# Another order of the four query tiles' work in the first attention's step

## The chip, the cores and the metric

One core of a Trainium2 chip runs the whole program. The metric is the device time of one execution in microseconds (us). The kernel before takes 1942.56 us (median of three runs, 1938.8 to 1943.24).

Engines are named as in the profile: PE is TensorE (matmuls; PEld its weight loads), DVE is VectorE, ACT is ScalarE, POOL is GpSimd, SP is SyncE, which here only issues DMA transfers. Each engine works through its own list of instructions in order and waits at semaphores for the others.

## The reference

One decoder layer on x, 8 sequences of 128 tokens with 512 channels, in float32:

```
x = x + attention(layernorm(x))      # 32 heads of 128, 8 key/value heads, 512 cached keys + 128 new ones
x = x + cross_attention(layernorm(x), ctx)   # 32 heads, position bias, mask
x = x + ffn(layernorm(x))            # 512 -> 2048 -> 512, gelu
```

The change is in the first line. Its core, with `b` and `l` running over all 1024 tokens:

```
q = rope(x @ wq.T);  k = rope(x @ wk.T);  v = x @ wv.T
k_full = concat(k_cache[block_idx], k[0]);  v_full = concat(v_cache[block_idx], v[0])
scores = einsum('bhld,bhtd->bhlt', q, k_full) / sqrt(128)
out = einsum('bhlt,bhtd->bhld', softmax(scores), v_full)
return out @ wo.T
```

## The kernel before

**Three passes for each product.** PE multiplies in a reduced format, so every operand is kept as a pair, a rounded `_hi` and the remainder `_lo`, and each product is hi*hi + hi*lo + lo*hi (`mm3`, lines 1327 to 1331). ACT makes the `_hi` by a copy, DVE or POOL the `_lo` by a subtraction.

**A step is half a head.** The first attention has 64 units, `UNITS`: for each of 32 heads two halves of 512 tokens, each of four query tiles j = 0..3 of 128 tokens. One split copy of K and one of V serve four units; the next K is made in steps n = 1 modulo 4, the next V in steps n = 3 modulo 4, so that every odd step makes one of the two. The loop `a_step` is written five times, once for each engine, and step n works on several units at once:

- unit n+1: scores, row maximum, exponential and transpose of its four tiles. Scores of tile j go to `S_bank[j % 2]` (two banks), so tile j waits until the exponential of tile j-2 has read the bank. PE makes the scores (`scores`, L1409), DVE the negated maximum (`maxes`, L959), ACT the exponential into `prob[:, j % 2]` (`exps`, L610), DVE transposes it in blocks of 32 into `probT` (`turn`, L967). The fourth tile's transpose stands at the start of the next step.
- unit n: SP moves `probT` by 16 transfers into `pT_lo` (`a_turn`, L284), once its fourth transpose is done. 
- unit n-1: ACT rounds the five key tiles t of what has arrived to `pT_hi` (`prob_hi`, L551), POOL makes the rest `pT_lo` (L460), and PE multiplies them with V into `O_bank` (`pv`). After the last key tile ACT and DVE take the result out as `oT_hi` (`out_hi`, L551) and `oT_lo` (`out_lo`, L972), in the step after.
- unit n-2: PE multiplies each of its four tiles by the output weights into `W_bank[j % 2]` (`head_out`, which for tile 0 waits for `oT_lo`), and DVE divides by the row sum and adds to `xacc` (`accumulate`, L978).
- unit n+2: PE makes its queries in `M_bank` (`queries`, in two halves of six matmuls), ACT rounds them (`q_hi`, L551), DVE makes `q_lo` (L1043).

**The rest of ACT's list.** In even steps ACT also rounds the query weights and output weights of a head to come (`wq_split`, `raw_split`), for which POOL makes the low parts at the end of the same step. In odd steps it makes `K_hi` or `V_hi` last, and DVE makes `K_lo` (L947) or `V_lo` (L953) last.

**The order on each engine is written out by hand.** PE's step before (S scores of a tile, Q a half of the queries, O an output product, V a key tile's product):

```
S0 Q01 S1 O0 V0 Q23 S2 V1 V2 O1 S3 V3 O2 O3 V4
```

DVE's order before: transpose 3, add 2 of unit n-3, max 0, `oT_lo`, add 3 of unit n-3, reciprocal, transpose 0, max 1, add 0, transpose 1, max 2, `q_lo`, transpose 2, add 1, max 3. So adds 2 and 3 of a unit stand a step later than adds 0 and 1.

Of the kernel before, what the change touches and what calls it, by code (L numbers as in the profile page):

```python
# [9 lines left out]
ALU = mybir.AluOpType  # L10
# [8 lines left out]
NH, NKV = 32, 8  # L19
# [8 lines left out]
UNITS = 2 * NH  # L28
# [6 lines left out]
def decoder_layer(nc, x, ctxT, mask, fcos, fsin, wq, wk, wv, wo, kc, vc, bidx,  # L35
# [3 lines left out]
    with ExitStack() as ctx:  # L39
# [23 lines left out]
        rinv = sb(ctx, "rinv", [P, 4, 4])  # L63
# [9 lines left out]
        with ExitStack() as ph:  # L73
# [4 lines left out]
            q_hi, q_lo = pair(ph, "q", [P, 2, HALF])  # L78
# [116 lines left out]
        W_bank = [bank[:, 4 + i, :] for i in range(2)]  # L195
# [48 lines left out]
        def _(sp):  # L244
# [41 lines left out]

            def a_load(it, u):
                h, hp = it * 4 + u // 2, (u // 2) % 2
                if u % 2 == 0 and (not isinstance(h, int) or h + 3 < NH):
                    sp.wait_ge(a["rot"], h + 2)  # L290
                    sp.dma_start(wq_raw[:, (hp + 1) % 2],
                                 wq[bass.ds(h + 3, 1)].rearrange("a p c n -> (a p) c n"))\
                      .then_inc(s_wqraw[(hp + 1) % 2], 16)
                if u % 2 and (not isinstance(h, int) or h + 2 < NH):
                    sp.wait_ge(a["wohi"], h + 1)
                    sp.wait_ge(a["wolo"], h + 1)
                    sp.dma_start(wo_raw[:, hp], wo[bass.ds(h + 2, 1)].rearrange("a p n -> (a p) n"))\
                      .then_inc(s_woraw[hp], 16)
# [78 lines left out]
            for n in range(FUNITS):  # L377
                k, ch = n % 2, n % NF
# [168 lines left out]
        def _(act):  # L547
# [102 lines left out]
            def a_step(it, u):  # L650
# [16 lines left out]
                for j in range(4):  # L667
                    for t_ in ((0, 1), (2,), (3, 4), ())[j]:
                        prob_hi(t_)
                    if j == 2 and more2:  # L670
                        act.wait_ge(a["q"], n + 3)
                        copy(q_hi[:, k], M_bank).then_inc(a["qhi"], 1)
                    if more1:
                        exps(n + 1, u + 1, j)
                    if j == 2 and k == 0:
# [181 lines left out]
        def _(dve):  # L857
# [151 lines left out]
            def a_step(it, u):  # L1009
# [3 lines left out]
                here, outs = (not static or n < UNITS), (not static or n > 1)  # L1013
                late = not static or n > 2

                def add(m, j):

                    accumulate(a, n - m, (u + 4 - m) % 4, (u - m) % 2, j, W_bank[j % 2], None)

                if here:  # L1020
                    turn(n, it, u, 3)
                if late:
                    add(3, 2)
                if more1:
                    maxes(n + 1, 1 - k, 0)
                if outs:
                    out_lo(n - 1)
                if late:
                    add(3, 3)
                if here:  # L1030
                    v.reciprocal(rinv[:, u % 4, :], rowsum[:, u % 4, :]).then_inc(a["rinv"], 1)
                if more1:
                    turn(n + 1, it, u + 1, 0)
                    maxes(n + 1, 1 - k, 1)
                if outs:
                    dve.wait_ge(a["rinv"], n - 1)
                    add(2, 0)
                if more1:
                    turn(n + 1, it, u + 1, 1)
                    maxes(n + 1, 1 - k, 2)  # L1040
                if more2:
                    dve.wait_ge(a["qhi"], n + 3)
                    v.tensor_tensor(q_lo[:, k], M_bank, q_hi[:, k], ALU.subtract).then_inc(a["qlo"], 1)  # L1043
                if more1:
                    turn(n + 1, it, u + 1, 2)
                if outs:
                    add(2, 1)
                if more1:
                    maxes(n + 1, 1 - k, 3)
                if u % 2 == 1 and (not static or n // 4 + 1 < UNITS // 4):  # L1050
# [14 lines left out]
            dve.wait_ge(a["rinv"], UNITS)  # L1065
            for i in (2, 3):
                accumulate(a, UNITS - 2, (UNITS - 2) % 4, UNITS % 2, i, W_bank[i % 2], None)
            dve.wait_ge(a["y"], LAST1 - 4)
# [255 lines left out]
        def _(pe):  # L1324
# [138 lines left out]
            def a_step(it, u):  # L1463
# [4 lines left out]
                values_, outs = (not static or n > 0), (not static or n > 1)  # L1468

                def S(j):  # L1470
                    if more1:
# [5 lines left out]
                        scores(n + 1, 1 - k, ((u + 1) // 4) % 2, j)  # L1477

                def Q(*chunks):
                    if more2:  # L1480
                        queries(n + 2, h + 1, ((u + 2) // 2) % 2, k, chunks)

                def O(j):
                    if outs:
                        head_out(n - 2, h - 1, ((u - 2) // 2) % 2, j, W_bank[j % 2])

                def V(*tiles):
                    if values_:
                        for t_ in tiles:
                            pv(n - 1, it, u - 1, t_)  # L1490

                S(0)
                Q(0, 1)
                S(1)
                O(0)
                V(0)
                Q(2, 3)
                S(2)
                V(1, 2)
                O(1)  # L1500
                S(3)
                V(3)
                O(2)
                O(3)
                V(4)

# [299 lines left out]
```

## Time and profile before

| | |
|---|---|
| median of three runs | 1942.56 us |
| the profiled execution's own time | 1942.56 us |
| its span, first to last instruction | 1940.8 us |
| PE busy | 1890.5 us, 97% |
| PEld busy | 1625.5 us, 84% |
| DVE busy | 1347.5 us, 69% |
| ACT busy | 1030.7 us, 53% |
| POOL busy | 963.3 us, 50% |
| mean granted clock of TensorE | 0.993 |

The step's loop fills the span from about 60 us to 850 us; what follows is the cross attention and the feed-forward stage. Busy shares say little here, since all engines follow one another through the same step. What is to be read is the timeline of one pair of steps (an even and an odd one, since the lists of ACT, DVE, POOL and SP alternate), where the same pattern comes again after every pair. In a timeline a row's first number is when the instruction started, the second how long it took, and the square brackets tell how long its engine stood idle before it and who released it. On DVE and ACT a following instruction can start a little before the one ahead has ended.

### The profile page before, as it was taken

The page shows a single profiled execution, that of the slowest core. Times are in us where ns is not written, and L with a number is a line of the kernel's source. Part 1 is how long each engine was busy: PE and PEld are TensorE (multiplying, and loading weights), DVE is VectorE, ACT ScalarE, POOL GpSimd, SP SyncE. Part 2 cuts the span into 40 slices and gives each one's busy share as a digit, 9 for nine tenths or more (in the row PEclk, how much of TensorE's full clock was granted, in tenths as well). Part 3 has the DMA queues.
Part 4 walks back from the last instruction along what each step waited for, and adds up shares of the span by engine and source line. Part 5 has one row for each costly group of instructions (what it writes and reads, how often), then busy time and mean ns, then how long its engine had stood idle before and what let it go on. Part 6 is the DMA issues. An engine that isn't in the chain of part 4 may idle for free.

```text
span 1940.8 us, 31760 instructions
## 1 busy us (share of the span) xinstructions
PE 1890.5 (97%) x10146; PEld 1625.5 (84%) x10146; DVE 1347.5 (69%) x2177; ACT 1030.7 (53%) x2265; POOL 963.3 (50%) x771
## 2 busy tenths in 40 slices
PE   8899999999999999998999999999999999999998
PEld 6788888888888888876888888888888888888887
DVE  7788888888888888867666666666667666667132
ACT  4666666666666666655444444444444444446444
POOL 3777777777777777772332332323233223214643
PEclk9999999999999999998999999999999999999999
DMA  7555444445445444551111111011111011002232
GB/s 253 129 126 123 122 122 122 120 122 122 123 124 123 122 121 121 153 136 50 47 34 41 46 46 46 24 39 46 46 46 46 28 46 46 25 23 87 92 115 80
DMA packets 98361, 169.03 MB, mean 87 GB/s; under 512 B 24834, under 2 KB 31106, under 8 KB 97794
## 3 DMA queue, kind: packets, MB, share of 16 engines
q1 hardware_dynamic: 98306, 168.33, 31.9%
q8 instruction: 31, 0.51, 0.1%
q14 instruction: 24, 0.20, 0.0%
HBM read 82.26 MB, written 2.10 MB: 43 GB/s over the span
## 4 chain that ended last, share of the span: by engine, by line
PE 80%; DVE 10%; issue 5%; ACT 3%; SPq 1%; POOL 0%; DMA 0%; DVEq 0%; ACTq 0%
PE bank L1329 22%; PE bank L1330 21%; PE bank L1331 21%; PE bank L1409 7%; DVE negmax L959 4%; DVE xacc L978 2%; PE bank L1552 2%; PE bank L1553 2%; PE bank L1597 2%; PE bank L1598 2%; PE bank L1607 1%; DVE probT L967 1%; ACT prob L610 1%; DVE oT_lo L972 1%; PE bank L1399 1%
## 5 line engine op out<-in xcount | busy, mean ns | idle before, releaser
L460 POOL TENSOR_TENSOR pT_lo<-pT_lo,pT_hi 128x512 fp32r<-128x512 f32 x320 | 407.4, 1297 | 190.2 <-ACT pT_hi L551 190.2
L978 DVE SCALAR_TENSOR_TENSOR xacc<-bank,rinv,xacc 128x512 f32<-128x512 f32 x504 | 363.8, 733 | 5.0 <-PE bank L1331 5.0
L610 ACT ACTIVATE prob<-bank,negmax 128x640 f32<-128x640 f32 x256 | 203.8, 796 | 273.0 <-DVE negmax L959 272.6
L967 DVE STREAM_TRANSPOSE probT<-prob 128x640 f32<-128x640 f32 x256 | 214.4, 838 | 82.4 <-ACT prob L610 82.3
L959 DVE TENSOR_REDUCE negmax<-bank 128x1 f32<-128x640 f32 x256 | 206.8, 808 | 21.1 <-PE bank L1409 14.9
L443 POOL TENSOR_TENSOR xwo_lo<-xwo_raw,xwo_hi 128x512 fp32r<-128x512 f32 x32 | 41.4, 1292 | 332.7 <-ACT xwo_hi L551 332.7
L551 ACT ACTIVATE pT_hi<-pT_lo 128x512 fp32r<-128x512 f32 x320 | 185.8, 622 | 7.3 <-DMA pT_lo<-probT 7.3
L443 POOL TENSOR_TENSOR xwq_lo<-xwq_raw,xwq_hi 128x512 fp32r<-128x512 f32 x32 | 41.4, 1293 | 285.2 <-ACT xwq_hi L551 285.2
L719 ACT ACTIVATE xprob<-xscore,negmax 128x128 f32<-128x128 f32 x256 | 99.5, 392 | 91.9 <-DVE negmax L1151 91.9
L1329 PE MATMUL bank<-wx_hi,cT_hi 128*128 128x256 f32 x512 | 142.1, 278 | 1.1 <-DVE xk L1087 1.1
L1331 PE MATMUL bank<-wx_hi,cT_lo 128*128 128x256 f32 x512 | 141.9, 277 | 0.0
L1330 PE MATMUL bank<-wx_lo,cT_hi 128*128 128x256 f32 x512 | 141.8, 277 | 0.0
L1329 PE MATMUL bank<-wo_hi,oT_hi 128*128 128x512 f32 x256 | 104.8, 409 | 28.2 <-DVE oT_lo L972 23.2
L443 POOL TENSOR_TENSOR w_lo<-w_raw,w_hi 128x512 fp32r<-128x512 f32 x64 | 84.4, 1322 | 93.6 <-ACT w_hi L551 93.4
L1329 PE MATMUL bank<-pT_hi,V_hi 128*128 128x512 f32 x320 | 126.1, 394 | 4.3 <-POOL pT_lo L460 4.3
L1330 PE MATMUL bank<-pT_lo,V_hi 128*128 128x512 f32 x320 | 126.0, 394 | 0.0
L1331 PE MATMUL bank<-pT_hi,V_lo 128*128 128x512 f32 x320 | 124.7, 390 | 0.0
L551 ACT ACTIVATE xV_hi<-bank 128x512 fp32r<-128x512 f32 x64 | 38.2, 597 | 159.5 <-PE bank L1331 159.5
L1409 PE MATMUL bank<-K_hi,q_hi 128*128 128x320 f32 x512 | 116.9, 309 | 4.2 <-ACT prob L610 4.2
L1196 DVE TENSOR_TENSOR xq_lo<-bank,xq_hi 128x512 fp32r<-128x512 f32 x62 | 42.9, 692 | 108.2 <-ACT xq_hi L551 108.2
L1409 PEld LDWEIGHTS bank<-K_hi,q_hi 128*128 128x128 f32 x512 | 96.1, 189 | 25.7 <-ACT prob L610 3.3
L1409 PE MATMUL bank<-K_hi,q_lo 128*128 128x320 f32 x512 | 117.2, 310 | 0.0
(197 smaller groups left out, 5591.5 us busy)
## 6 DMA issues: line engine op xcount, KB each, us to landing
pT_lo<-probT SPq DMA_DIRECT2D x1024, 80.0 KB, 2.1
w_raw<-in_w SPq DMA_DIRECT2D x64, 256.0 KB, 2.8
wx_raw<-in_wq SPq DMA_DIRECT2D x32, 256.0 KB, 2.7
wo_raw<-in_wo SPq DMA_DIRECT2D x32, 256.0 KB, 2.7
wx_raw<-in_xwv SPq DMA_DIRECT2D x16, 512.0 KB, 3.2
xwk_raw<-in_xwk SPq DMA_DIRECT2D x32, 256.0 KB, 3.2
xwq_raw<-in_xwq SPq DMA_DIRECT2D x32, 256.0 KB, 3.1
xwo_raw<-in_xwo SPq DMA_DIRECT2D x32, 256.0 KB, 2.6
```

Of the source, the lines that this page charges most:

```text
L443: g.tensor_tensor(dst, raw, hi, ALU.subtract).then_inc(lo_sem, 1)
L460: g.tensor_tensor(tile, tile.bitcast(F32), four(pT_hi[:, j, :]), ALU.subtract).then_inc(a["pTlo"], 1)
L551: return s.activation(dst, src, ACT.Copy)
L610: s.activation(prob[:, i % 2, :].rearrange("p (a t) -> p a t", a=2), S_bank[i % 2], ACT.Exp, bias=negmax[:, u % 2, i:i + 1], scale=1.0, ac ...
L719: s.activation(xprob[:, slot, i, :], xscore[:, slot, i, :], ACT.Exp, bias=negmax[:, slot, i:i + 1], scale=1.0, accum_out=rowsum[:, slot, i ...
L959: v.tensor_reduce(negmax[:, slot, i:i + 1], S_bank[i % 2], mybir.AxisListType.XY, ALU.max, negate=True).then_inc(a["max"], 1)
L967: v.transpose(probT[:, u % 2, :, :, i * 32:(i + 1) * 32], prob[:, i % 2, :].rearrange("p (t j n) -> p j t n", j=4, n=32)).then_inc(a["turn ...
L978: v.scalar_tensor_tensor(xacc[:, 4 * half + i, :], M, rinv[:, k, i:i + 1], xacc[:, 4 * half + i, :], ALU.mult, ALU.add).then_inc(sems["y"], 1)
L1329: t.matmul(dst, w[0], m[0], start=start, stop=False)
L1330: t.matmul(dst, w[0], m[1], start=False, stop=False)
L1331: return t.matmul(dst, w[1], m[0], start=False, stop=stop)
L1409: last = t.matmul(S_bank[i % 2][:, hf, :], w[:, k, cols], K[m][:, ks, hf * TH:(hf + 1) * TH], start=(j == 0), stop=(j == 2))
```

## The change

The four tiles' work is put in one repeating form on each engine. Nothing is computed otherwise, and the number of matmuls, copies, maxima and adds stays what it was.

- PE: S0 Q01 O0 / S1 Q23 O1 V0 / S2 O2 V1 V2 / S3 O3 V3 V4. All four output products of a unit now stand one behind each of the scores.
- ACT: `pT_hi` tiles 0 | 1 | 2, 3 | 4 ahead of the exponentials 0 | 1 | 2 | 3 (before 0, 1 | 2 | 3, 4 | none), and `q_hi` behind exponential 1 (before: ahead of exponential 2 and behind tiles 3, 4).
- DVE: `oT_lo` directly behind transpose 3; then for each tile max, add, transpose; `q_lo` behind max 1 and ahead of add 1 (before: behind max 2). Adds 2 and 3 are in the same step as adds 0 and 1, so the two that stood behind the loop go.
- SP: the load of the next output weights (`wo_raw`) is issued in even steps, behind the load of the query weights, and not in odd steps; it waits for `wo_hi` and `wo_lo` of the current head as before.

```diff
--- before.py
+++ after.py
@@ -285,13 +285,15 @@
                                      probT[i * 32:(i + 1) * 32, u % 2, j]).then_inc(s_pT[u % 2], 16)
 
             def a_load(it, u):
+                if u % 2:
+                    return
                 h, hp = it * 4 + u // 2, (u // 2) % 2
-                if u % 2 == 0 and (not isinstance(h, int) or h + 3 < NH):
+                if not isinstance(h, int) or h + 3 < NH:
                     sp.wait_ge(a["rot"], h + 2)
                     sp.dma_start(wq_raw[:, (hp + 1) % 2],
                                  wq[bass.ds(h + 3, 1)].rearrange("a p c n -> (a p) c n"))\
                       .then_inc(s_wqraw[(hp + 1) % 2], 16)
-                if u % 2 and (not isinstance(h, int) or h + 2 < NH):
+                if not isinstance(h, int) or h + 2 < NH:
                     sp.wait_ge(a["wohi"], h + 1)
                     sp.wait_ge(a["wolo"], h + 1)
                     sp.dma_start(wo_raw[:, hp], wo[bass.ds(h + 2, 1)].rearrange("a p n -> (a p) n"))\
@@ -665,13 +667,13 @@
                 if not static or n > 1:
                     out_hi(n - 2)
                 for j in range(4):
-                    for t_ in ((0, 1), (2,), (3, 4), ())[j]:
+                    for t_ in ((0,), (1,), (2, 3), (4,))[j]:
                         prob_hi(t_)
-                    if j == 2 and more2:
+                    if more1:
+                        exps(n + 1, u + 1, j)
+                    if j == 1 and more2:
                         act.wait_ge(a["q"], n + 3)
                         copy(q_hi[:, k], M_bank).then_inc(a["qhi"], 1)
-                    if more1:
-                        exps(n + 1, u + 1, j)
                     if j == 2 and k == 0:
                         if not static or h + 2 < NH:
                             wq_split(h + 2, hp)
@@ -1011,42 +1013,24 @@
                 static = isinstance(n, int)
                 more1, more2 = (not static or n + 1 < UNITS), (not static or n + 2 < UNITS)
                 here, outs = (not static or n < UNITS), (not static or n > 1)
-                late = not static or n > 2
-
-                def add(m, j):
-
-                    accumulate(a, n - m, (u + 4 - m) % 4, (u - m) % 2, j, W_bank[j % 2], None)
-
                 if here:
                     turn(n, it, u, 3)
-                if late:
-                    add(3, 2)
-                if more1:
-                    maxes(n + 1, 1 - k, 0)
                 if outs:
                     out_lo(n - 1)
-                if late:
-                    add(3, 3)
                 if here:
                     v.reciprocal(rinv[:, u % 4, :], rowsum[:, u % 4, :]).then_inc(a["rinv"], 1)
-                if more1:
-                    turn(n + 1, it, u + 1, 0)
-                    maxes(n + 1, 1 - k, 1)
-                if outs:
-                    dve.wait_ge(a["rinv"], n - 1)
-                    add(2, 0)
-                if more1:
-                    turn(n + 1, it, u + 1, 1)
-                    maxes(n + 1, 1 - k, 2)
-                if more2:
-                    dve.wait_ge(a["qhi"], n + 3)
-                    v.tensor_tensor(q_lo[:, k], M_bank, q_hi[:, k], ALU.subtract).then_inc(a["qlo"], 1)
-                if more1:
-                    turn(n + 1, it, u + 1, 2)
-                if outs:
-                    add(2, 1)
-                if more1:
-                    maxes(n + 1, 1 - k, 3)
+                for j in range(4):
+                    if more1:
+                        maxes(n + 1, 1 - k, j)
+                    if j == 1 and more2:
+                        dve.wait_ge(a["qhi"], n + 3)
+                        v.tensor_tensor(q_lo[:, k], M_bank, q_hi[:, k], ALU.subtract).then_inc(a["qlo"], 1)
+                    if outs:
+                        if j == 0:
+                            dve.wait_ge(a["rinv"], n - 1)
+                        accumulate(a, n - 2, (u + 2) % 4, k, j, W_bank[j % 2], None)
+                    if more1 and j < 3:
+                        turn(n + 1, it, u + 1, j)
                 if u % 2 == 1 and (not static or n // 4 + 1 < UNITS // 4):
                     pair_ = (it + (u // 4 + 1) // 2, (u // 4 + 1) % 2, it * 2 + u // 4 + 2)
                     last_ = static and n // 4 + 2 == UNITS // 4
@@ -1063,8 +1047,6 @@
             for u in range(1, 9):
                 a_step(7, u)
             dve.wait_ge(a["rinv"], UNITS)
-            for i in (2, 3):
-                accumulate(a, UNITS - 2, (UNITS - 2) % 4, UNITS % 2, i, W_bank[i % 2], None)
             dve.wait_ge(a["y"], LAST1 - 4)
             ln_stats(0)
             out_lo(UNITS)
@@ -1466,8 +1448,7 @@
                 static = isinstance(n, int)
                 more1, more2 = (not static or n + 1 < UNITS), (not static or n + 2 < UNITS)
                 values_, outs = (not static or n > 0), (not static or n > 1)
-
-                def S(j):
+                for j in range(4):
                     if more1:
                         if j == 0:
                             pe.wait_ge(a["qlo"], n + 2)
@@ -1475,34 +1456,13 @@
                                 pe.wait_ge(a["Klo"], it * 2 + u // 4 + 2)
                         pe.wait_ge(a["exp"], 4 * n + 4 + j - 1)
                         scores(n + 1, 1 - k, ((u + 1) // 4) % 2, j)
-
-                def Q(*chunks):
-                    if more2:
-                        queries(n + 2, h + 1, ((u + 2) // 2) % 2, k, chunks)
-
-                def O(j):
+                    if more2 and j < 2:
+                        queries(n + 2, h + 1, ((u + 2) // 2) % 2, k, (2 * j, 2 * j + 1))
                     if outs:
                         head_out(n - 2, h - 1, ((u - 2) // 2) % 2, j, W_bank[j % 2])
-
-                def V(*tiles):
                     if values_:
-                        for t_ in tiles:
+                        for t_ in ((), (0,), (1, 2), (3, 4))[j]:
                             pv(n - 1, it, u - 1, t_)
-
-                S(0)
-                Q(0, 1)
-                S(1)
-                O(0)
-                V(0)
-                Q(2, 3)
-                S(2)
-                V(1, 2)
-                O(1)
-                S(3)
-                V(3)
-                O(2)
-                O(3)
-                V(4)
 
             for u in range(9):
                 a_step(0, u)
```

DVE, in an even step of the loop, from the transpose of tile 0 (L967) on, before:

```order
L967 STREAM_TRANSPOSE probT<-prob 128x20x32
L958 REGISTER_ALU
L959 TENSOR_REDUCE negmax<-bank 128x1
L977 ISA
L978 SCALAR_TENSOR_TENSOR xacc<-bank,rinv,xacc 128x512
L967 STREAM_TRANSPOSE probT<-prob 128x20x32
L958 REGISTER_ALU
L959 TENSOR_REDUCE negmax<-bank 128x1
L1042 REGISTER_ALU
L1043 TENSOR_TENSOR q_lo<-bank,q_hi 128x512
L967 STREAM_TRANSPOSE probT<-prob 128x20x32
```

The same stretch in the changed kernel, where the transpose is L969, the maximum L961, the add L980 and `q_lo` L1027:

```order
L969 STREAM_TRANSPOSE probT<-prob 128x20x32
L960 REGISTER_ALU
L961 TENSOR_REDUCE negmax<-bank 128x1
L1026 REGISTER_ALU
L1027 TENSOR_TENSOR q_lo<-bank,q_hi 128x512
L979 REGISTER_ALU
L980 SCALAR_TENSOR_TENSOR xacc<-bank,rinv,xacc 128x512
L969 STREAM_TRANSPOSE probT<-prob 128x20x32
L960 REGISTER_ALU
L961 TENSOR_REDUCE negmax<-bank 128x1
```

`q_lo` has moved from behind the maximum of tile 2 to behind the maximum of tile 1, ahead of the add and of the transpose of tile 1.

ACT, in an even step, from the exponential of tile 1 (L610) on, before:

```order
L610 ACTIVATE prob,rowsum<-bank,negmax 128x640
L551 ACTIVATE pT_hi<-pT_lo 128x512 x2
L671 REGISTER_ALU
L551 ACTIVATE q_hi<-bank 128x512
L607 REGISTER_ALU
L610 ACTIVATE prob,rowsum<-bank,negmax 128x640
L592 REGISTER_ALU
L551 ACTIVATE wx_hi<-wq_rot 128x512
L551 ACTIVATE wo_hi<-wo_raw 128x512
L607 REGISTER_ALU
L610 ACTIVATE prob,rowsum<-bank,negmax 128x640
```

The same stretch in the changed kernel, where the exponential is L612:

```order
L612 ACTIVATE prob,rowsum<-bank,negmax 128x640
L675 REGISTER_ALU
L553 ACTIVATE q_hi<-bank 128x512
L553 ACTIVATE pT_hi<-pT_lo 128x512 x2
L609 REGISTER_ALU
L612 ACTIVATE prob,rowsum<-bank,negmax 128x640
L594 REGISTER_ALU
L553 ACTIVATE wx_hi<-wq_rot 128x512
L598 ISA
L553 ACTIVATE wo_hi<-wo_raw 128x512
L553 ACTIVATE pT_hi<-pT_lo 128x512
```

`pT_hi` before the exponential of tile 2 was tiles 3 and 4 and is now tiles 2 and 3; tile 4 stands alone behind the two weight copies, ahead of the exponential of tile 3.

## Rows read from the trace of the kernel before

**Rows 1.** the waits, whole span; columns: engine line waited for, us in total, times, longest us

```profile
PE bank L1329 <- DVE oT_lo L972: 23.2, 31, 2.5
```

**Rows 2.** the timeline of PE in a pair of steps; columns: start us, us, instruction, idle before it

```profile
406.68 0.49 PE L1329 MATMUL bank<-wo_hi,oT_hi 128*128 128x512 f32 x1 [0.57 <-DVE oT_lo L972]
...
416.09 0.45 PE L1409 MATMUL bank<-K_hi,q_hi 128*128 128x320 f32 x2
...
416.96 0.39 PE L1329 MATMUL bank<-xT_hi,wx_hi 128*128 128x512 f32 x1
...
418.35 0.45 PE L1409 MATMUL bank<-K_hi,q_hi 128*128 128x320 f32 x2
...
421.97 0.45 PE L1409 MATMUL bank<-K_hi,q_hi 128*128 128x320 f32 x2
...
432.42 0.49 PE L1329 MATMUL bank<-wo_hi,oT_hi 128*128 128x512 f32 x1 [0.59 <-DVE oT_lo L972]
```

**Rows 3.** the same timeline, DVE

```profile
417.16 0.82 DVE L959 TENSOR_REDUCE negmax<-bank 128x1 f32<-128x640 f32 x1
...
419.98 0.79 DVE L959 TENSOR_REDUCE negmax<-bank 128x1 f32<-128x640 f32 x1
...
423.04 0.82 DVE L959 TENSOR_REDUCE negmax<-bank 128x1 f32<-128x640 f32 x1 [0.48 <-PE bank L1409]
...
424.82 0.85 DVE L967 STREAM_TRANSPOSE probT<-prob 128x640 f32<-128x640 f32 x1 [0.35 <-ACT prob L610]
...
425.59 0.71 DVE L978 SCALAR_TENSOR_TENSOR xacc<-bank,rinv,xacc 128x512 f32<-128x512 f32 x1
...
426.22 0.81 DVE L959 TENSOR_REDUCE negmax<-bank 128x1 f32<-128x640 f32 x1
...
428.74 0.83 DVE L947 TENSOR_TENSOR K_lo<-K_all,K_hi 128x640 fp32r<-128x640 f32 x1 [1.72 <-ACT K_hi L551]
...
429.49 0.84 DVE L967 STREAM_TRANSPOSE probT<-prob 128x640 f32<-128x640 f32 x1
...
431.61 0.68 DVE L972 TENSOR_TENSOR oT_lo<-bank,oT_hi 128x512 fp32r<-128x512 f32 x1
```

**Rows 4.** the same timeline, ACT

```profile
416.78 1.15 ACT L551 ACTIVATE pT_hi<-pT_lo 128x512 fp32r<-128x512 f32 x2
...
418.10 0.80 ACT L610 ACTIVATE prob<-bank,negmax 128x640 f32<-128x640 f32 x1 [0.17 <-DVE negmax L959]
...
420.80 0.80 ACT L610 ACTIVATE prob<-bank,negmax 128x640 f32<-128x640 f32 x1 [1.29 <-DVE negmax L959]
...
423.90 0.80 ACT L610 ACTIVATE prob<-bank,negmax 128x640 f32<-128x640 f32 x1 [0.69 <-DVE negmax L959]
...
427.06 0.80 ACT L610 ACTIVATE prob<-bank,negmax 128x640 f32<-128x640 f32 x1 [2.27 <-DVE negmax L959]
...
427.85 0.73 ACT L551 ACTIVATE K_hi<-K_all 128x640 fp32r x1
```

**Rows 5.** page, part 5; behind the bar: busy us, mean ns of one, idle before

```profile
L551 ACT ACTIVATE pT_hi<-pT_lo 128x512 fp32r<-128x512 f32 x320 | 185.8, 622 | 7.3 <-DMA pT_lo<-probT 7.3
```

**Rows 6.** the same timeline, POOL

```profile
417.48 3.81 POOL L460 TENSOR_TENSOR pT_lo<-pT_lo,pT_hi 128x512 fp32r<-128x512 f32 x3 [1.99 <-ACT pT_hi L551]
```

**Rows 7.** timeline of ACT and DVE where the attention loop ends

```profile
854.38 0.58 ACT L551 ACTIVATE oT_hi<-bank 128x512 fp32r<-128x512 f32 x1
...
854.99 0.69 DVE L972 TENSOR_TENSOR oT_lo<-bank,oT_hi 128x512 fp32r<-128x512 f32 x1 [0.90 <-ACT oT_hi L551]
```

**Rows 8.** the same timeline of the pair, SP: the issue of one step's turned tiles

```profile
416.42 10.02 SPq L284 DMA_DIRECT2D pT_lo<-probT  x16
```

**Rows 9.** page, part 6; columns: issues, KB each, median us to landing

```profile
pT_lo<-probT SPq DMA_DIRECT2D x1024, 80.0 KB, 2.1
```

**Rows 10.** busy time by stretch; columns: stretch, us, busy PE PEld DVE ACT POOL, clock, DMA, GB/s

```profile
789.00:797.00 8.00, 6.76 (x36) 5.73 (x35) 7.68 (x12) 4.92 (x11) 4.10 (x4) 1.00 0.33 83
...
856.00:860.00 4.00, 4.00 (x12) 2.76 (x12) 2.63 (x5) 1.56 (x3) 4.00 (x3) 0.59 0.63 155
```

## The prediction

> **What bounds the kernel now.** I read three views in this order. First the waits: the one place in the attention loop at which PE stands still is output product 0, which waits for `oT_lo`, 31 times and 23.2 us in all [rows 1]. Then PE's timeline over one pair of steps, to see how much time that is: from one stalled O0 to the next is 432.42 - 406.68 = 25.74 us [rows 2]. PE's own work is found from the starts: a scores tile 0.87 (416.09 to 416.96), half the queries 1.39 (to 418.35), so any group of three 512-column matmuls 0.69 [rows 2]. A step has four scores tiles, two query halves and nine groups (four O, five V): 3.48 + 2.78 + 6.21 = 12.47, a pair 24.94. So 25.74 - 24.94 = 0.80 us a pair is PE's whole loss here, and some 31 x 0.80 = 25 us is the most that an order can win.
>
> Last I followed that stall back through the timelines, since it tells how long each hop between engines is. PE runs freely from O0 (406.68) to S2 (421.97); max 2 423.04, exponential 423.90, transpose 424.82, add 425.59, max 3 426.22, exponential 427.06, `K_hi` 427.85, `K_lo` 428.74, transpose 3 429.49, then an add and max 0 up to `oT_lo` 431.61, and O0 432.42 [rows 2 to 4]. So already before the change the loop from tile to tile over DVE and ACT is nearly as long as PE's work: PE sets the pace, and the loop over the others adds 0.80 us a pair.
>
> **The hops**, from start to start. max to exponential: 0.94, 0.82, 0.86, 0.84 for tiles 0 to 3 [rows 3, 4]. Exponential to its transpose 0.92 (423.90 to 424.82). Transpose to what follows on DVE 0.77, add to next 0.63 [rows 3]; both are the duration less 0.08, so max (0.82) to next 0.74 and `oT_lo` or `q_lo` (0.68) to next 0.60. From max 0 to max 1 are 2.82 us, with max, `oT_lo`, add, reciprocal and transpose in them: 2.82 - 0.74 - 0.60 - 0.63 - 0.77 leaves 0.08 for the reciprocal. Exponential to next on ACT 0.79 (427.06 to 427.85); copy to next copy 0.53 (two take 1.15, one 0.62) [rows 4, 5]. `pT_hi` to `pT_lo` 0.70 (416.78 to 417.48), a `pT_lo` 3.81/3 = 1.27 [rows 4, 6], and 0.13 more until PE starts, as from the end of `oT_lo` (432.29) to O0 [rows 2, 3]: 1.40. `q_hi` to `q_lo` as `oT_hi` to `oT_lo`, 0.61 [rows 7]. `K_hi` to `K_lo` 0.89, `K_lo` to transpose 0.75 [rows 3, 4]. PE to DVE or ACT: the group plus 0.20, as S2 421.97 to max 423.04 is 0.87 + 0.20; after an O product 0.89. A PE restart costs 0.10 (the first matmul is 0.49 long, else 0.39) [rows 2].
>
> **The change part by part.**
>
> *`q_hi` and `q_lo`.* Before, between max 1 and transpose 1 lay 0.82 + 0.92 = 1.74 us with the add inside them. Now `q_lo` stands between, and it waits for `q_hi`, which ACT does only behind exponential 1, which waits for max 1. So: 0.82, then 0.79 to `q_hi`, 0.61 to `q_lo`, 0.60 to add 1, 0.63 to transpose 1 = 3.45 us, 1.71 more, in every step. DVE stands idle for 0.82 + 0.79 + 0.61 - 0.74 = 1.5 us of it. What is queued behind is everything of tiles 1 to 3.
>
> *Add 0 ahead of transpose 0.* It waits for output product 0, behind which the transpose now stands. In odd steps, where O0 is late, this puts the DVE chain behind PE's.
>
> *`pT_hi` tile 4* goes from ahead of exponential 2 to behind it, and in even steps behind the two weight copies as well. V4 closes PE's step, so PE waits for `pT_lo` 4.
>
> *`oT_lo` and the late adds.* One add and max 0 leave the way from transpose 3 to `oT_lo` (1.4 us won), but O0 is due 0.87 us earlier after the start of PE's step, and transpose 3 itself is late by the above.
>
> *PE's order* moves no work (12.47 a step), and S2 now comes 0.87 + 1.39 + 0.69 + 0.69 = 3.64 us behind S1; it is not what is late. The two adds that stood behind the loop are moved into it, at no cost beside what follows there.
>
> *SP.* Two instructions are moved: in even steps the load of `wo_raw` now waits for the same step's `wo_lo`, which POOL makes behind `pT_lo` 4. The next step's 16 issues stand behind it on SP. By the sum below `pT_lo` 4 starts 1.40 + 0.79 = 2.2 us before the odd step does, three POOL instructions of 1.27 end 1.6 us into it, and one more issue (10.02/16 = 0.63) lets the 16 begin at 2.2. They take 10.0 us [rows 8] and land 2.1 later [rows 9]: at 14.3. ACT wants the first of these tiles behind `K_hi` and `oT_hi`, which by the sum is at 14.3 as well. Late tiles have a cover: from `K_hi` to exponential 0 the DVE chain needs 0.89 + 0.75 + 0.77 + 0.60 + 0.08 + 0.94 = 4.0 us, ACT's own list only 0.79 + 0.53 + 0.53 = 1.9. So I take 0; with the 2.1 us of cover gone each us later costs a us a pair, and the bounds are 0 and, for 3 us more than the median landing, +1 us a pair.
>
> **The sum.** Both kinds of step are now one closed chain, from max 0 of an even step to max 0 of the next even step:
> - Even step, max 0 to V4: 0.94 + 0.92 + 0.77 (max 1) + 0.82 + 0.79 + 0.61 + 0.60 + 0.63 (transpose 1) + 0.77 (max 2) + 0.86 + 0.79 + 0.53 + 0.53 (`pT_hi` 4) + 0.70 + 1.40 = 11.66.
> - On PE: V4 0.69 + 0.10, S0 0.87, Q01 1.39, O0 to add 0 0.89 = 3.94.
> - Odd step, add 0 to exponential 2: 0.63 + 0.77 + 0.82 + 0.79 + 0.61 + 0.60 + 0.63 + 0.77 + 0.86 = 6.48.
> - To the next max 0: 0.92 + 0.77 + 0.84 + 0.79 (`K_hi`) + 0.89 + 0.75 (transpose 3) + 0.77 + 0.60 + 0.08 = 6.41.
>
> Together 28.49 us a pair, against 25.74: +2.75. The steps from 2 to 61 are 30 pairs, so +83 us. PE's idle time of 28.5 - 24.9 = 3.6 us a pair would be about 1.7 at V4 in even steps, 0.8 at V4 in odd ones, 0.6 at O0 in even ones, and restarts. The profiled execution took 1942.56, 1.8 outside its span, and is itself the median: 1942.6 + 83 = **2025 us**, with an own range of 2005 to 2045 (0.02 us on each of 38 hops is 23 us over 30 pairs).
>
> **Rivals.**
>
> *Only the even step pays.* From V4 of the even step to V4 of the odd one the chain is 3.94 + 6.48 + 0.79 + 0.70 + 1.40 = 13.3 us against PE's 12.5; the rest of the pair is 15.2. If the odd chain is 0.8 shorter than I make it, PE's rate holds there, and a pair costs 15.2 + 12.5 = 27.7, +59 us, **2001**. For it: it needs only 0.05 us off each of 17 hops. Against: the same hops, put end to end in the old order, were all read from the trace and none is guessed except `q_lo`.
>
> *The clock falls.* PE now stands 1.7 us still once in each pair. The trace shows both outcomes: a stall of 8.00 - 6.76 = 1.24 us left the clock at 1.00 [rows 10], and the longest, 2.5 us [rows 1], behind the `oT_lo` of [rows 7], was followed by 4 us at a mean clock of 0.59: 0.82 of them, 3.3 us, at 1.2 instead of 2.4 GHz, and 1.6 us of work lost [rows 10]. If every pair paid that: +49 more, **2074**. [...] The 1.24 us row speaks against it for short stalls, the 2.5 us row for it.
>
> *Faster.* With `oT_lo` directly behind transpose 3, O0's wait goes, PE runs at 24.94 a pair, and 0.80 x 30 = 24 us are won: **1918**. Its place is the hop from max 1 to `q_lo`. For it: DVE has idle time now, 0.35 us before a transpose and 1.72 before `K_lo` [rows 3]. It decides once the chain of 28.49 is shorter than 25.74, which is 2.75 less, most of the 3.4 us that `q_lo` adds in a pair. Nothing in the program lets `q_hi` run ahead of exponential 1, so I hold it for nearly excluded.
>
> **How the numbers follow.** Forecast 0.65, only the even step 0.14, clock 0.14 (in part or whole, 2045 to 2074), faster or no change 0.07. The range 1990 to 2055 takes in a third of the SP bound's +30 and leaves out the faster case and the upper half of the clock's. A difference of 0.3% (6 us) is about what a measurement tells from none: faster 0.04, same 0.03, slower 0.93.
>
> **What would show it.** In the changed profile: starts of O0 in even steps are 28.5 us apart; DVE idle 1.5 us ahead of `q_lo` in each of some 60 steps, released by `q_hi`; PE waiting for `pT_lo` about 60 times, longer every second time; SP's `wo_raw` issue directly ahead of a set of 16; clock 1.00 through the loop; nothing changed behind 850 us but the offset. Pairs of 27.6 us would show the first rival, matmuls of 0.63 us in the loop the second, and pairs below 25.74 would make the prediction wrong.

## The result

The changed kernel takes 2030.61 us (median of four runs, 2030.18 to 2031.62) against 1941.96 for the kernel before: slower by a ratio of 1.046, 95% interval 1.0442 to 1.0478. The forecast was 2025 us. First the page of the changed kernel, its span and PE's line (busy us, share of the span, instructions):

```profile
span 2031.1 us, 31742 instructions
...
PE 1914.9 (94%) x10146; PEld 1616.6 (80%) x10146; DVE 1357.4 (67%) x2177; ACT 1027.5 (51%) x2265; POOL 977.7 (48%) x771
```

The matmuls are the same 10146. The span has grown by 90.3 us. PE's busy time has grown by 24.4 of them, but not its work: a matmul's row is 0.39 us long where two starts are 0.23 apart, so the first 0.16 us of every wait count as busy, and the first matmul behind a wait is 0.10 longer; 0.26 us at the 61 waits for `pT_lo` that are new are 16 of the 24, and the rest is not followed up here. Where the waits lie is told by the waits of the changed kernel (us in total, times, longest us):

```profile
PEld bank L1311 <- POOL pT_lo L462: 101.8, 117, 2.0
...
DVE q_lo L1027 <- ACT q_hi L553: 89.8, 62, 2.0
...
PE bank L1311 <- POOL pT_lo L462: 63.6, 65, 1.6
...
DVE xacc L980 <- PE bank L1313: 45.0, 68, 2.3
...
PE bank L1311 <- DVE oT_lo L974: 28.7, 31, 2.8
```

Before, the one such row for PE within the loop's pattern was O0 behind `oT_lo` [rows 1]. Now PE also waits 65 times for `pT_lo` (4 times before, at the loop's two ends), and DVE 62 times for `q_hi`, 89.8 / 62 = 1.45 us each time. The row of 45.0 us is above all add 0, which now stands ahead of transpose 0 and waits for output product 0. PE's timeline over one pair of steps shows the pattern, which repeats through the loop:

```profile
501.86 0.49 PE L1311 MATMUL bank<-wo_hi,oT_hi 128*128 128x512 f32 x1 [0.82 <-DVE oT_lo L974]
...
513.27 0.50 PE L1311 MATMUL bank<-pT_hi,V_hi 128*128 128x512 f32 x1 [1.53 <-POOL pT_lo L462]
...
526.55 0.50 PE L1311 MATMUL bank<-pT_hi,V_hi 128*128 128x512 f32 x1 [0.54 <-POOL pT_lo L462]
...
530.68 0.49 PE L1311 MATMUL bank<-wo_hi,oT_hi 128*128 128x512 f32 x1 [0.90 <-DVE oT_lo L974]
```

From O0 to O0 it is 530.68 - 501.86 = 28.82 us, where [rows 2] have 25.74; over ten pairs the mean is 28.74. With the 0.16 us that the brackets leave out, V4 of the even step is 1.69 us late, V4 of the odd step 0.70, O0 of the even step 0.98 to 1.06, and each restart costs another 0.10. That is 3.7 us a pair, the difference between 28.8 and PE's own 24.9 but for 0.2. The hops behind V4, in DVE's, ACT's and POOL's timelines of the same pair:

```profile
504.36 0.79 DVE L961 TENSOR_REDUCE negmax<-bank 128x1 f32<-128x640 f32 x1
...
506.58 0.69 DVE L1027 TENSOR_TENSOR q_lo<-bank,q_hi 128x512 fp32r<-128x512 f32 x1 [1.44 <-ACT q_hi L553]
...
507.19 0.74 DVE L980 SCALAR_TENSOR_TENSOR xacc<-bank,rinv,xacc 128x512 f32<-128x512 f32 x1
...
507.85 0.83 DVE L969 STREAM_TRANSPOSE probT<-prob 128x640 f32<-128x640 f32 x1
...
527.89 1.24 DVE L949 TENSOR_TENSOR K_lo<-K_all,K_hi 128x640 fp32r<-128x640 f32 x1 [1.04 <-ACT K_hi L553]
...
529.05 0.83 DVE L969 STREAM_TRANSPOSE probT<-prob 128x640 f32<-128x640 f32 x1
```

```profile
505.18 0.80 ACT L612 ACTIVATE prob<-bank,negmax 128x640 f32<-128x640 f32 x1 [1.14 <-DVE negmax L961]
...
505.96 0.59 ACT L553 ACTIVATE q_hi<-bank 128x512 fp32r<-128x512 f32 x1
...
510.73 0.62 ACT L553 ACTIVATE wo_hi<-wo_raw 128x512 fp32r<-128x512 f32 x1
...
511.25 0.62 ACT L553 ACTIVATE pT_hi<-pT_lo 128x512 fp32r<-128x512 f32 x1
...
527.02 0.73 ACT L553 ACTIVATE K_hi<-K_all 128x640 fp32r x1
```

```profile
511.95 1.27 POOL L462 TENSOR_TENSOR pT_lo<-pT_lo,pT_hi 128x512 fp32r<-128x512 f32 x1 [2.25 <-ACT pT_hi L553]
...
527.71 2.01 POOL L428 TENSOR_TENSOR wq_sin<-wx_raw,ropeq 128x256 f32<-128x256 f32 x2
```

Read them across: max 1 504.36, exponential 1 505.18, `q_hi` 505.96, `q_lo` 506.58, add 1 507.19, transpose 1 507.85. That is 3.49 us from max to transpose (the prediction had 3.45). `wo_hi` 510.73, `pT_hi` 4 511.25, `pT_lo` 4 511.95, and V4 513.27. And `K_lo`, which took 0.83 us in [rows 3], takes 1.24 here, with transpose 3 1.16 behind it where there were 0.75.

SP's timeline has the load of `wo_raw` directly ahead of a set of 16 as foreseen (the row of 20 holds the first four of the next set too); the window row behind it (stretch, us, busy PE PEld DVE ACT POOL, clock, DMA share, GB/s) shows that TensorE's granted clock was 1.00 from 100 to 870 us:

```profile
515.87 0.34 SPq L299 DMA_DIRECT2D wo_raw<-in_wo  x1
...
516.80 15.52 SPq L284 DMA_DIRECT2D pT_lo<-probT  x20
```

```profile
100.00:870.00 770.00, 693.44 (x3384) 571.21 (x3383) 574.66 (x831) 430.34 (x886) 527.49 (x428) 1.00 0.44 110
```

Behind that stretch, still in the attention loop, it fell once. The last odd step with copies makes `K_lo` and `V_lo` both, so `oT_lo` is later, PE stands still for 2.03 us, and some 1.4 us after its restart its matmuls are 0.63 us long instead of 0.39:

```profile
876.68 0.50 PE L1311 MATMUL bank<-wo_hi,oT_hi 128*128 128x512 f32 x1 [2.03 <-DVE oT_lo L974]
...
878.95 0.63 PE L1312 MATMUL bank<-xT_lo,wx_hi 128*128 128x512 f32 x1
```

From 878.1 to 881.4 us the starts are 0.43 apart instead of 0.23, which is the lower of the clock's two levels, 1.2 GHz: 3.3 us, and by an estimate from the starts 1.6 us of work lost, once.

### The profile page after: what moved, and what is told of

The parts are those of the page before. It is cut to its first block, busy times and chain, and to the rows that moved or that the text cites. A ratio compares the mean times of both kernels' runs of the same rounds, so it can differ in the third digit from the quotient of the medians.

```text
span 2031.1 us, 31742 instructions
## 1 busy us (share of the span) xinstructions
PE 1914.9 (94%) x10146; PEld 1616.6 (80%) x10146; DVE 1357.4 (67%) x2177; ACT 1027.5 (51%) x2265; POOL 977.7 (48%) x771
## 4 chain that ended last, share of the span: by engine, by line
PE 54%; POOL 20%; issue 17%; DVE 5%; ACT 2%; SPq 1%; DMA 0%; POOLq 0%; DVEq 0%; ACTq 0%
PE bank L1311 15%; PE bank L1313 15%; PE bank L1312 15%; POOL pT_lo L462 13%; POOL wq_sin L428 2%; POOL wx_lo L441 2%; PE bank L1512 2%; POOL wq_rot L425 2%; PE bank L1513 1%; PE bank L1557 1%; PE bank L1558 1%; PE bank L1567 1%; DVE probT L969 1%; POOL wo_lo L445 1%; DVE negmax L961 1%
## 5 line engine op out<-in xcount | busy, mean ns | idle before, releaser
L980 DVE SCALAR_TENSOR_TENSOR xacc<-bank,rinv,xacc 128x512 f32<-128x512 f32 x504 | 367.7, 740 | 45.1 <-PE bank L1313 45.0
L612 ACT ACTIVATE prob<-bank,negmax 128x640 f32<-128x640 f32 x256 | 203.5, 795 | 350.5 <-DVE negmax L961 348.7
L969 DVE STREAM_TRANSPOSE probT<-prob 128x640 f32<-128x640 f32 x256 | 214.6, 838 | 36.4 <-ACT prob L612 36.4
L961 DVE TENSOR_REDUCE negmax<-bank 128x1 f32<-128x640 f32 x256 | 201.2, 786 | 0.6 <-PE bank L1391 0.4
L553 ACT ACTIVATE pT_hi<-pT_lo 128x512 fp32r<-128x512 f32 x320 | 192.5, 625 | 7.1 <-DMA pT_lo<-probT 6.7
L1311 PE MATMUL bank<-pT_hi,V_hi 128*128 128x512 f32 x320 | 134.9, 422 | 63.7 <-POOL pT_lo L462 63.6
L1311 PEld LDWEIGHTS bank<-pT_hi,V_hi 128*128 128x128 f32 x320 | 59.9, 187 | 112.2 <-POOL pT_lo L462 101.8
```

Of the source, the lines that this page charges most:

```text
L553: return s.activation(dst, src, ACT.Copy)
L612: s.activation(prob[:, i % 2, :].rearrange("p (a t) -> p a t", a=2), S_bank[i % 2], ACT.Exp, bias=negmax[:, u % 2, i:i + 1], scale=1.0, ac ...
L961: v.tensor_reduce(negmax[:, slot, i:i + 1], S_bank[i % 2], mybir.AxisListType.XY, ALU.max, negate=True).then_inc(a["max"], 1)
L969: v.transpose(probT[:, u % 2, :, :, i * 32:(i + 1) * 32], prob[:, i % 2, :].rearrange("p (t j n) -> p j t n", j=4, n=32)).then_inc(a["turn ...
L980: v.scalar_tensor_tensor(xacc[:, 4 * half + i, :], M, rinv[:, k, i:i + 1], xacc[:, 4 * half + i, :], ALU.mult, ALU.add).then_inc(sems["y"], 1)
L1311: t.matmul(dst, w[0], m[0], start=start, stop=False)
```

## The experiments

Theory: the time is the length of one closed chain over ACT, DVE, POOL and PE, 28.5 us a pair of steps by the prediction's sum, and PE's own 24.9 are the floor under it. Rivals: PE's new order costs by itself; SP's moved load holds the turned tiles; stalls add up singly. Each run was timed beside the kernel before on the same chip, at 1942.4 to 1942.7. The pair is read from ten pairs of PE's timeline in each run.

| run | median, us | ratio to before, 95% | pair, us |
|---|---|---|---|
| kernel before | 1942 | | 25.74 |
| changed kernel | 2030.6 | 1.0442 to 1.0478 | 28.74 |
| x1 `q` put back | 1961.8 | 1.0081 to 1.0120 | 26.42 |
| x2 tile 4 put back | 1970.0 | 1.0124 to 1.0164 | 26.64 |
| x3 both put back | 1945.6 | 1.0010 to 1.0032 | 25.83 |
| x5 before, `q` alone moved | 2027.9 | 1.0423 to 1.0458 | 28.59 |
| x6 before, PE's order alone | 2023.3 | 1.0398 to 1.0433 | 28.48 |
| x7 SP put back | 2031.4 | 1.0439 to 1.0474 | 28.75 |
| x8 no products on POOL | 2019.6 | 1.0384 to 1.0418 | 28.35 |
| x4 before, K and V copies early | 1916.5 | 0.9851 to 0.9897 | 24.88 |
| x9 x3 and copies early | 1924.0 | 0.9883 to 0.9916 | 25.13 |
| x10 changed, copies ahead of tile 4 | 2019.2 | 1.0377 to 1.0411 | 28.26 |
| x11 changed, copies behind tile 4 | 2010.3 | 1.0328 to 1.0362 | 28.05 |

### One part undone: x1, x2, x3

x1 puts `q_hi` and `q_lo` back:

```diff
-                    if more1:
-                        exps(n + 1, u + 1, j)
-                    if j == 1 and more2:
+                    if j == 2 and more2:
                         act.wait_ge(a["q"], n + 3)
                         copy(q_hi[:, k], M_bank).then_inc(a["qhi"], 1)
+                    if more1:
+                        exps(n + 1, u + 1, j)
...
-                    if j == 1 and more2:
+                    if j == 2 and more2:
                         dve.wait_ge(a["qhi"], n + 3)
```

> The changed kernel with q_hi and q_lo alone put back to where they were (q_hi ahead of exponential 2, q_lo behind max 2). Theory, the closed chain over DVE and ACT: 1.7 us a step leave the chain, which is then shorter than PE's work in odd steps; what is left is PE's wait for pT_lo 4 in even steps (0.7 us) and for oT_lo (0.7 to 1.1), 26.6 to 27.0 us a pair, in all 1965 to 1977. Rival, PE's order itself costs the time (scores evenly spaced and output product 0 early): 2030, no change. Rival, SP's load behind wo_lo holds the turned tiles: 2030, no change.

It came to 1961.8, 69 us less than the changed kernel and a little under the range. PE's waits over one pair, from its timeline:

```profile
493.41 0.49 PE L1311 MATMUL bank<-wo_hi,oT_hi 128*128 128x512 f32 x1 [0.61 <-DVE oT_lo L974]
...
503.63 0.50 PE L1311 MATMUL bank<-pT_hi,V_hi 128*128 128x512 f32 x1 [0.44 <-POOL pT_lo L462]
```

O0 waits 0.61 and V4 of the even step 0.44; the odd V4 does not wait at all. `K_lo` is back at a median of 0.826 us as well.

x2 puts key tile 4 back alone:

```diff
-                    for t_ in ((0,), (1,), (2, 3), (4,))[j]:
+                    for t_ in ((0,), (1,), (2, 3, 4), ())[j]:
```

> The changed kernel with pT_hi of key tile 4 put ahead of exponential 2, and nothing else. Theory, the chain: PE no longer waits for pT_lo 4, neither in even steps (1.7 us) nor in odd ones (0.7), but the rest of the chain stays as long, and more of it comes out at output product 0 (1.5 to 1.9 us): 26.7 to 27.2 us a pair, 1966 to 1978. Rival, the stalls add up on their own (each taken away gives back what it costs): 2.4 us a pair, 1958. Rival, PE's order: 2030.

1970.0. The one wait left in a pair:

```profile
496.58 0.49 PE L1311 MATMUL bank<-wo_hi,oT_hi 128*128 128x512 f32 x1 [1.29 <-DVE oT_lo L974]
```

No V4 waits, but O0 does for 1.29 us: a part of what was seen at V4 has moved there. `K_lo` is at 0.83 us here too.

x3 has both edits.

> The changed kernel with both put back: q_hi and q_lo behind max 2, and pT_hi of key tile 4 ahead of exponential 2. PE's new order, the adds in one step, oT_lo directly behind transpose 3 and SP's load stay. Theory: the chain is shorter than PE's work everywhere but ahead of output product 0, 25.8 us a pair, or 26.2 if K_lo stays at 1.2 us: 1941 to 1953. Rival, PE's order costs by itself: above 1965. Rival, the two single gains (55 to 65 us each) add: 1905 to 1920, which is below PE's own work.

1945.6. The waits of two successive pairs:

```profile
482.77 0.49 PE L1311 MATMUL bank<-wo_hi,oT_hi 128*128 128x512 f32 x1 [0.70 <-DVE oT_lo L974]
...
508.55 0.49 PE L1311 MATMUL bank<-wo_hi,oT_hi 128*128 128x512 f32 x1 [0.62 <-DVE oT_lo L974]
```

The two single gains, 68.8 and 60.6 us, would make 129 us; together they gave 85. Two reasons can be read off. `K_lo` is back at 0.83 us in x1 and in x2, so its 12 us (x8 below) are counted in both. And 28.74 - 129/30 = 24.4 us a pair would lie below PE's own 24.9: at x3's 25.83 PE stands still only at O0, and no order can win more than that wait. PE's new order, the adds in one step, `oT_lo` directly behind transpose 3 and SP's load together are within 3 us of the old arrangement (ratio 1.0021, a small loss but outside the noise).

### One part done alone: x5, x6

x5 is the kernel before with `q_hi` behind exponential 1 and `q_lo` behind max 1, as in the diff of x1 read backwards.

> The kernel before with q_hi and q_lo alone moved as in the change (q_hi behind exponential 1, q_lo behind max 1). Theory: this one edit makes the chain longer than PE's work in every step, 28.7 to 29.1 us a pair, 2025 to 2037. Rival, the cost is in the edits together and each alone is small: 1945 to 1960. Rival, PE's order is the cause: 1942.

2027.9: this edit alone costs nearly what the whole change costs. PE's waits in a pair:

```profile
481.98 0.50 PE L1329 MATMUL bank<-wo_hi,oT_hi 128*128 128x512 f32 x1 [0.77 <-DVE xacc L978]
...
495.54 0.50 PE L1329 MATMUL bank<-wo_hi,oT_hi 128*128 128x512 f32 x1 [0.76 <-DVE xacc L978]
...
501.57 0.49 PE L1329 MATMUL bank<-wo_hi,oT_hi 128*128 128x512 f32 x1 [1.24 <-DVE oT_lo L972]
```

They are at other places than in the changed kernel (O3 behind add 1, twice, and O0), and the sum is nearly the same, 2.77 us in the brackets against 2.89: where PE stands still is not where the time is made.

x6 is the kernel before with the changed kernel's PE step, `S0 Q01 O0 / S1 Q23 O1 V0 / S2 O2 V1 V2 / S3 O3 V3 V4`.

> The kernel before with PE's new order alone. Theory: an order on PE costs nothing by itself but has to fit the others'; the adds 2 and 3 still stand a step later, so output products 0 and 3 wait for them and for oT_lo: 28.6 to 29.0 us a pair, 2023 to 2035. Rival, PE's order is free in either kernel: 1942 to 1950.

2023.3, with waits for the adds and, above all, for `oT_lo`:

```profile
483.82 0.49 PE L1329 MATMUL bank<-wo_hi,oT_hi 128*128 128x512 f32 x1 [0.20 <-DVE oT_lo L972]
...
492.63 0.50 PE L1329 MATMUL bank<-wo_hi,oT_hi 128*128 128x512 f32 x1 [0.41 <-DVE xacc L978]
...
498.67 0.49 PE L1329 MATMUL bank<-wo_hi,oT_hi 128*128 128x512 f32 x1 [1.44 <-DVE oT_lo L972]
...
507.47 0.50 PE L1329 MATMUL bank<-wo_hi,oT_hi 128*128 128x512 f32 x1 [0.41 <-DVE xacc L978]
```

So the new order of PE costs 81 us in the old surroundings, and in x3, with the new ones, all of it together costs 3. It fits DVE's new order, not the old one; whether it needs the adds or `oT_lo` where they now stand, no run separates. A cost "of PE's order" does not exist by itself, and the single costs of the edits, 85 and 81 us here, do not add to the 88 of the whole.

### SP: x7

```diff
-                if u % 2:
-                    return
...
-                if not isinstance(h, int) or h + 2 < NH:
+                if u % 2 and (not isinstance(h, int) or h + 2 < NH):
                     sp.wait_ge(a["wohi"], h + 1)
```

> The changed kernel with SP's load of wo_raw put back into odd steps. Theory: the turned tiles land 2 us ahead of where ACT's chain needs them, with or without the edit: 2028 to 2031, no change. Rival, SP's wait for wo_lo delays the next step's 16 transfers: each us of it shows as a us a pair, 1985 to 2010.

2031.4, the changed kernel's time: the moved load costs nothing, though it holds the 16 transfers of the odd step back. They begin at 516.80 in the changed kernel, 2.7 us after that step's first scores at 514.08, and at 514.24 in x7.

### Why `K_lo` takes 1.24 us: x8

> The changed kernel without the products with cosine and sine on POOL inside the attention loop (lines 423 and 426 of the kernel before); only their sum is still made, so the query weights of heads 3 and later are not those of the reference. POOL then stands idle while DVE makes K_lo and V_lo. Theory: K_lo takes 1.23 us in the changed kernel and 0.83 before because POOL reads at the same time; it falls to 0.83, and with it the pair from 28.76 to 28.35 us, 2018. Rival, K_lo is long for another reason (K_hi just written, a transfer): it stays at 1.2 and the time at 2030.

2019.6, 11 us less than the changed kernel. The 16 instructions of `K_lo` (minimum, median and maximum in ns), first in the changed kernel, then here:

```profile
L949 DVE TENSOR_TENSOR K_lo<-K_all,K_hi x16: 814/1238/1349, 31.2 to 872.7; 128x640 fp32r<-128x640 f32 x16
```

```profile
L952 DVE TENSOR_TENSOR K_lo<-K_all,K_hi x16: 817/826/827, 31.0 to 861.2; 128x640 fp32r<-128x640 f32 x16
```

That is the theory's 0.41 us; the pair falls from 28.74 to 28.35 us, and 30 x 0.39 = 12 us of the time with it. In the changed kernel POOL's first `wq_sin` product starts at 527.71, and `K_lo` at 527.89 beside it; POOL's two products take 2.01 us there and 1.43 in x4. In the kernel before the `K_lo` of [rows 3] starts when POOL's rotation is as good as over (it ends at 428.86). The Trainium skill (SBUF — State Buffer, Who interferes with whom) says that a VectorE instruction with two inputs in SBUF contends with a GpSimd instruction that reads SBUF, and that the loser is blocked for the whole of the other instruction. `K_lo` reads `K_all` and `K_hi`, both in SBUF. The trace agrees: the first product takes 0.73 us and ends at 528.44, and `K_lo` ends at 529.13, 0.69 behind it. In x4, x10 and x11 the same instruction or `V_lo` starts beside other instructions of POOL and takes 1.22, 1.01 and 1.65 us, and each time its end is 0.67 to 0.69 behind the end of POOL's. POOL's second product, which starts while `K_lo` runs, takes 1.32 us instead of 0.73. The maxima and `q_lo`, which read PSUM, are not longer (0.79 and 0.69).

### What beats both kernels: x4, and x9 to x11

The stall at O0 that the kernel before has lies behind `K_hi`, which follows exponential 3, and `K_lo` behind that [rows 3, 4]. x4 is the kernel before with ACT's copy moved ahead of exponential 3, where ACT waits 2.27 us for max 3 anyway [rows 4]:

```diff
                 for j in range(4):
+                    if j == 3 and u % 2 == 1 and (not static or n // 4 + 1 < UNITS // 4):
...
+                            k_group(*pair_)
...
+                            v_group(*pair_)
                     for t_ in ((0, 1), (2,), (3, 4), ())[j]:
```

> The kernel before with one edit: ACT makes K_hi or V_hi ahead of exponential 3 and no longer behind it; DVE's list stays. Theory: ACT idles there for max 3 anyway (2.3 us in odd steps), and K_lo then fills the 0.95 us that DVE waits between max 3 and transpose 3, so the chain from S3 to oT_lo is some 1.6 us shorter and the 0.8 us wait of output product 0 goes: 24.9 to 25.1 us a pair, 1916 to 1920. Rival, that wait hangs on something else (PE's last key tile, the copy oT_hi): 1940, no change. Rival, K_lo now collides with POOL's reads and takes 1.2 us: no more than 0.3 us beyond its cover, 1917 to 1925.

1916.5 us, ratio 0.9874. From DVE's timeline, max 3, the low part, transpose 3:

```profile
487.20 0.81 DVE L959 TENSOR_REDUCE negmax<-bank 128x1 f32<-128x640 f32 x1
...
487.93 1.22 DVE L953 TENSOR_TENSOR V_lo<-V_all,V_hi 128x640 fp32r<-128x640 f32 x1
...
489.07 0.83 DVE L967 STREAM_TRANSPOSE probT<-prob 128x640 f32<-128x640 f32 x1
```

The low part starts as max 3 is done, without waiting, and costs next to nothing in spite of its 1.22 us (it collides with POOL here too), because DVE would wait for exponential 3 in any case. PE is busy for 717.13 of 720 us in the loop:

```profile
100.00:820.00 720.00, 717.13 (x3628) 622.68 (x3627) 619.87 (x895) 466.22 (x954) 563.28 (x456) 1.00 0.53 129
```

x9 is x3 with the same move.

> The changed kernel with q_hi, q_lo and key tile 4 put back and, as well, K_hi or V_hi made ahead of exponential 3. Theory: the chain is shorter than PE's work at every place, so the changed kernel's order of PE, of the adds and of oT_lo does as well as the old one: 25.0 us a pair, 1915 to 1920. Rival, the new order of PE or of the adds costs something of its own: 1925 or more.

1924.0, between the two kernels, 4 us above the theory's 1915 to 1920 and close to the rival's 1925. PE has no wait of any length, but at O0 a small gap comes in every pair:

```profile
420.37 0.39 PE L1313 MATMUL bank<-xT_hi,wx_lo 128*128 128x512 f32 x1
...
420.74 0.49 PE L1311 MATMUL bank<-wo_hi,oT_hi 128*128 128x512 f32 x1
```

The matmul before O0 starts at 420.37 and O0 at 420.74, 0.14 more than the usual 0.23, and O0 itself is 0.49 long instead of 0.39: 0.25 us a pair with 30 pairs are the 7.5 us to x4. `oT_lo` comes just as PE gets there. So the order of the changed kernel, mended, is still a little worse than the old one mended in the same way. The timeline points at `K_lo` again: it starts at 417.87 beside POOL and takes 1.40 us, and transpose 3 and `oT_lo` stand behind it. At 0.83 us `oT_lo` would end 0.57 us earlier, ahead of PE; that is worked out from the hops, and no run shows it.

x10 and x11 are the changed kernel with the move, and differ in this:

```diff
                 for j in range(4):
+                    for t_ in ((0,), (1,), (2, 3), (4,))[j]:
+                        prob_hi(t_)
                     if j == 3 and u % 2 == 1 and (not static or n // 4 + 1 < UNITS // 4):
...
-                    for t_ in ((0,), (1,), (2, 3), (4,))[j]:
-                        prob_hi(t_)
```

> The changed kernel with K_hi or V_hi made ahead of pT_hi of key tile 4 and of exponential 3. Theory: 0.8 us leave the way to transpose 3, but in odd steps 0.8 us come in ahead of pT_hi 4, on which PE's last product waits: 28.55 us a pair, 2015 to 2025. Rival, the copy gives what it gave in the kernel before wherever it stands, 25 us: 2005.

> The changed kernel with K_hi or V_hi made ahead of exponential 3 and behind pT_hi of key tile 4. Theory: the same edit one place later on ACT lies in ACT's own idle time and delays nothing: 27.8 us a pair, 1997 to 2004. Rival, the place does not matter: equal to the run before it.

2019.2 and 2010.3: the two differ by 9 us and only by one place on ACT. x10's odd V4 waits 1.15 us, where it was 0.54 in the changed kernel:

```profile
491.11 0.50 PE L1311 MATMUL bank<-pT_hi,V_hi 128*128 128x512 f32 x1 [1.15 <-POOL pT_lo L462]
...
505.47 0.50 PE L1311 MATMUL bank<-pT_hi,V_hi 128*128 128x512 f32 x1 [1.55 <-POOL pT_lo L462]
```

In x11 it is 0.52, as in the changed kernel, but O0 has a gap of the kind of x9's, with a wait of 0.20:

```profile
403.37 0.50 PE L1311 MATMUL bank<-pT_hi,V_hi 128*128 128x512 f32 x1 [0.52 <-POOL pT_lo L462]
...
406.80 0.49 PE L1311 MATMUL bank<-wo_hi,oT_hi 128*128 128x512 f32 x1 [0.20 <-DVE oT_lo L974]
```

The theory had 27.8 us a pair and 1997 to 2004; measured are 28.05, so this expectation was missed by 6 us. DVE's and POOL's rows at the second of these waits show what it left out:

```profile
403.59 1.65 DVE L949 TENSOR_TENSOR K_lo<-K_all,K_hi 128x640 fp32r<-128x640 f32 x1
...
403.27 1.29 POOL L425 TENSOR_TENSOR wq_rot<-wx_raw,ropeq 128x512 f32<-128x512 f32 x1
```

`K_lo` now meets POOL's product over nearly its whole length and takes twice its 0.83 us, with transpose 3 and `oT_lo` behind it. Without that, by the hops, O0 would not wait: 0.37 + 0.10 us a pair less, some 27.6, an estimate that no run tested.

## Why the prediction was right

**The bound.** That PE's whole loss was 0.80 us a pair is borne out by x4: with the wait gone a pair is 24.88 us, PE's work was put at 24.94. That the chain was right behind it is borne out by x5 and x6, where one edit each makes a pair 2.7 to 2.9 us longer.

**`q_hi` and `q_lo`.** 1.71 us a step more were forecast; it is 3.49 us where the kernel before has 1.74, so 1.75; DVE's idle time of 1.5 us was 1.45, 62 times. x5 shows that it suffices alone, x1 that most of the loss goes with it. 

**`pT_hi` tile 4.** 1.7 us at V4 of the even step and 0.8 at that of the odd one were forecast, 1.69 and 0.70 measured. x2 confirms the place.

**`oT_lo` and the late adds.** 0.6 us at O0 was too little: it is 0.98 to 1.06. This is the step that missed: the hop from `K_lo` to transpose 3 was taken as 0.75 us from the one stretch in [rows 3], where POOL's instruction was all but over, and measured 1.16. The trace of the kernel before had the longer ones too: its 16 `K_lo` take from 0.82 to 1.31 us. Whether two engines meet depends on the shifts that the change itself makes, and I had not asked what POOL does at that time. With x8's 11 us on it, this hop is more than the 5.6 us between forecast and result, so the number came out as near as it did partly because other errors went against it: the chain was put at 28.49 and is 28.74, 0.25 more with 0.41 on this hop. The others were a little shorter than put (V4 behind `pT_lo` 1.32 for 1.40, exponential 2 behind max 2 0.82 for 0.86).

**PE's order** was called free and not late. True inside the changed kernel (x3), false as a statement on the edit (x6).

**SP** was taken at 0 with bounds up to +1 us a pair, and is 0 (x7), though the 16 transfers begin 2.7 us into the odd step where 2.2 was the sum.

**The rivals.** The odd step did wait, so a pair was not 27.7 us. The clock did not fall pair by pair: PE's 1.7 us of standing still in each pair left the granted clock at 1.00 over 770 us. The Trainium skill (TensorE: Matmul & The Clock Gate, HAM oscillation) describes a loop whose waits are longer, 3 to 5 us each, and in which the clock falls anew at every one; with the waits of this loop that is not seen. It fell once, behind the 2.03 us at 876.68, for some 1.6 us of work, so "clock 1.00 through the loop" was right up to 870 us and missed there. The faster case was excluded by a chain 3.5 us above PE's work, but it was near in another place: one copy moved ahead of exponential 3 gives 1916.5 (x4), close to the 1918 that it named.

## What to carry to other kernels

When hand-written orders of several engines lock into one loop, write down the closed chain from start to start, once, from one period of the timeline: its length and the bottleneck's own work set the time here, and the costs of single edits neither add nor stay where they first show. A producer that waits for another engine (`q_lo` for `q_hi` behind an exponential) must not stand between two instructions that the chain needs; put such work where its engine waits anyway, as the copy of K ahead of exponential 3. And look up what an engine's neighbour does at the new time, since an operation's duration is not its own alone.

## What was not expected of the hardware

- A subtraction on DVE with both inputs in SBUF takes 1.24 us for 0.83 while POOL multiplies from SBUF, and POOL's two products 2.01 for 1.43 us (x8 takes POOL's away, and DVE's time returns to 0.83). In the changed kernel, x4, x10 and x11 DVE's ends 0.67 to 0.69 us behind POOL's, however early it started, and so takes up to 1.65 us (x11).
- Waits of PE of up to 1.7 us once in each pair, and in x10 of 1.55 and 1.15, left the granted clock at 1.00; one of 2.03 us was followed by 3.3 us at 1.2 GHz.
- A wait of PE that is nearly none is not free: where the semaphore comes just as PE arrives, 0.14 us of gap and a first matmul 0.10 longer remain (x9, 0.25 us a pair against x4).
